# First part of a four-batch layer written out per batch over four shared PSUM pairs

## The edit

The loop of the first part is gone and each batch's steps are functions called in one written order for all four batches. The eight banks are four pairs; the list FRONT says which pair every piece of work takes, and take_front waits until the piece that had the pair has been read. The transposes, projections, chunk states and mixing of batches 2 and 3 stand ahead of the q and k projections of batches 0 and 1. Chunk states, scans and mixing are done in halves of eight groups. The normalisation of the mixed rows goes from DVE to ScalarE (normalise_mixed), and so does the first tap of the convolution. The straight and the rotated projection have a semaphore and a pair each. In the setup, x is transposed first, the decay matrix is filled by ScalarE, w_carry is made behind w_chunk, only the first 128 columns of the constants are loaded ahead of the parameters' wait, and the weight copies of GpSimd come behind its first products. The slots' clearing on ScalarE is spread between the copies of v, and the first staging of the attention comes behind the third slot's clearing.

```diff
...
@@ -442,8 +447,21 @@
 
 
 
-        VC_CREDIT = ROPE_CREDIT = LOW_CREDIT = 1
-        STORED_CREDIT = 16
+        FRONT = [("x", 0, 0), ("setup", 0, 1), ("x", 1, 2), ("b", 0, 3), ("b", 1, 0),
+                 ("u0", 0, 1), ("u1", 0, 2), ("u0", 1, 3), ("u1", 1, 0), ("y", 0, 1), ("y", 1, 2),
+                 ("x", 2, 3), ("b", 2, 0), ("h", 0, 3), ("x", 3, 1), ("u0", 2, 0), ("b", 3, 1),
+                 ("u1", 2, 2), ("u0", 3, 0), ("h", 1, 1), ("u1", 3, 3), ("y", 2, 2), ("y", 3, 1),
+                 ("q", 0, 0), ("qr", 0, 3), ("k", 0, 0), ("h", 2, 2), ("kr", 0, 3), ("v", 0, 1),
+                 ("q", 1, 0), ("qr", 1, 2), ("k", 1, 3), ("h", 3, 1), ("kr", 1, 0), ("v", 1, 2),
+                 ("q", 2, 1), ("qr", 2, 3), ("k", 2, 0), ("kr", 2, 2), ("q", 3, 1), ("qr", 3, 3),
+                 ("k", 3, 0), ("kr", 3, 2), ("v", 2, 1), ("v", 3, 3)]
+        FRONT_AT = {(what, m): 2 * pair for what, m, pair in FRONT}
+        FRONT_BEFORE = {}
+        for i, (what, m, pair) in enumerate(FRONT):
+            earlier = [u[:2] for u in FRONT[:i] if u[2] == pair]
+            if earlier:
+                FRONT_BEFORE[what, m] = earlier[-1]
+
...
         def _(sp):
             for dst, src in (
-                (cst[:, :], const[:, 0:C_COS]), (small[:, :], const[:, C_DS:C_ALL]),
                 (lg_d[:, :], log_a), (cw_d[:, :], c_w),
                 (lg_g[:, :], log_a.rearrange("(g e) s -> g (e s)", e=8)),
                 (cw_g[:, :], c_w.rearrange("(g e) s -> g (e s)", e=8)),
-                (bw_s[:, :], b_w), (d_one[:, :], d_vec.rearrange("(o d) -> o d", o=1).broadcast_to([P, D])),
+                (bw_s[:, :], b_w), (cst[:, 0:P], const[:, 0:P]), (small[:, :], const[:, C_DS:C_ALL]), (d_one[:, :], d_vec.rearrange("(o d) -> o d", o=1).broadcast_to([P, D])),
             ):
                 sp.dma_start(dst, src).then_inc(s_params, 16)
...
-                (w_qkv[:, :], attn_w), (cos[:, :], const[:, C_COS:C_COS + T]),
+                (cst[:, P:C_COS], const[:, P:C_COS]), (w_qkv[:, :], attn_w), (cos[:, :], const[:, C_COS:C_COS + T]),
                 (sin[:, :], const[:, C_SIN:C_SIN + T]),
                 (w_proj[:, :], proj_w), (w_router[:, :], router_w),
...
+            def take_front(what, m):
+
+                if (what, m) not in FRONT_BEFORE:
+                    return
+                was, b = FRONT_BEFORE[what, m]
+                u, i = b % 2, b // 2
+                if was == "x":
                     pe.wait_ge(s_xTa[u], i + 1)
                     pe.wait_ge(s_xTd[u], i + 1)
-                    pe.wait_ge(s_rope[u], 2 * i + ROPE_CREDIT)
-                    for j in range(CH):
-
-                        last = mm(ps[:, 4 * u + 2, 0:P], b_pad[:, 112 - S * j:240 - S * j], xT[u][:, j, :],
-                                  start=(j == 0), stop=(j == CH - 1))
-                    last.then_inc(s_bt[u], 1)
+                elif was == "setup":
+                    pe.wait_ge(s_set_dve, 2)
+                elif was == "b":
+                    pe.wait_ge(s_btc[u], i + 1)
+                elif was == "u0":
+                    pe.wait_ge(s_scan[u], 2 * i + 1)
+                elif was == "u1":
+                    pe.wait_ge(s_scan[u], 2 * i + 2)
+                elif was == "y":
+                    pe.wait_ge(s_no[u], i + 1)
+                elif was == "h":
+                    pe.wait_ge(s_hT[u], i + 1)
+                elif was in ("q", "k"):
+                    pe.wait_ge(s_cos[was == "k"], b + 1)
+                elif was in ("qr", "kr"):
+                    pe.wait_ge(s_sin[was == "kr"], b + 1)
...
+            def chunk_states(h, m):
+                u, i, at = m % 2, m // 2, FRONT_AT[f"u{h}", m]
...
-                        y = ps[:, 4 * u + h, :]
-                        mm(y, bt[u][:, :], w_chunk[:, 8 * h:8 * h + 8, :, :].rearrange("p g r e -> p (g r e)"),
-                           start=True, stop=False, skip_group_check=True)
-                        mm(y, ident, xt[u][:, :, :].rearrange("p r (g e) -> p g r e", e=8)[:, 8 * h:8 * h + 8, :, :],
-                           start=False, stop=False, skip_group_check=True)
-                        for g in range(8):
-                            last = mm(y[:, 64 * g:64 * g + 64], hs[u][:, (8 * h + g) * P:(8 * h + g + 1) * P],
-                                      w_carry[:, 8 * h + g, :, :].rearrange("p r e -> p (r e)"),
-                                      start=False, stop=True, skip_group_check=True)
+                pe.wait_ge(s_btc[u], i + 1)
+                take_front(f"u{h}", m)
+                for g in range(8):
+                    c = 8 * (8 * h + g)
+
+                    last = mm(ps[:, at + g // 4, (g % 4) * P:(g % 4 + 1) * P],
+                              w_state[:, c:c + 8, :].rearrange("p d s -> p (d s)"), bt[u][:, :],
+                              start=(g % 4 == 0), stop=True, skip_group_check=True)
+                last.then_inc(s_u[u], 1)
+
+            def mix(h, m):
+                u, i, at = m % 2, m // 2, FRONT_AT["y", m]
+                pe.wait_ge(s_set_dve, 4)
+                pe.wait_ge(s_scan[u], 2 * i + h + 1)
+                pe.wait_ge(s_xd[u], i + 1)
+                if h == 0:
+                    take_front("y", m)
+
+                y = ps[:, at + h, :]
+                mm(y, bt[u][:, :], w_chunk[:, 8 * h:8 * h + 8, :, :].rearrange("p g r e -> p (g r e)"),
+                   start=True, stop=False, skip_group_check=True)
+                mm(y, ident, xt[u][:, :, :].rearrange("p r (g e) -> p g r e", e=8)[:, 8 * h:8 * h + 8, :, :],
+                   start=False, stop=False, skip_group_check=True)
+                for g in range(8):
+                    last = mm(y[:, 64 * g:64 * g + 64], hs[u][:, (8 * h + g) * P:(8 * h + g + 1) * P],
+                              w_carry[:, 8 * h + g, :, :].rearrange("p r e -> p (r e)"),
+                              start=False, stop=True, skip_group_check=True)
+                if h == 1:
                     last.then_inc(s_y[u], 1)
...
+                last.then_inc(s_v[u], 1)
+
+            turn_x(0)
+            turn_parameters()
+            turn_x(1)
+            project_inputs(0)
+            project_inputs(1)
+            chunk_states(0, 0)
+            chunk_states(1, 0)
+            chunk_states(0, 1)
+            chunk_states(1, 1)
+            mix(0, 0)
+            mix(1, 0)
+            mix(0, 1)
+            turn_x(2)
+            mix(1, 1)
+            project_inputs(2)
+            turn_hz(0)
+            turn_x(3)
+            chunk_states(0, 2)
+            project_inputs(3)
+            chunk_states(1, 2)
+            chunk_states(0, 3)
+            turn_hz(1)
+            chunk_states(1, 3)
+            mix(0, 2)
+            mix(1, 2)
+            mix(0, 3)
+            mix(1, 3)
+            pe.wait_ge(s_set_pool, 2)
+            pe.wait_ge(s_weights, 16 * 11)
+            project_qk("q", 0)
+            project_qk("qr", 0)
+            project_qk("k", 0)
+            turn_hz(2)
+            project_qk("kr", 0)
+            project_v(0)
+            project_qk("q", 1)
+            project_qk("qr", 1)
+            project_qk("k", 1)
+            turn_hz(3)
+            project_qk("kr", 1)
+            project_v(1)
+            for m in (2, 3):
+                for what in ("q", "qr", "k", "kr"):
+                    project_qk(what, m)
+            project_v(2)
+            project_v(3)
+
+
+            pe.wait_ge(s_cos[1], NB)
+            pe.wait_ge(s_sin[1], NB)
...
+            def normalise_mixed(m):
+                u, i = m % 2, m // 2
+                act.wait_ge(s_nb[u], i + 1)
+                y = banks(FRONT_AT["y", m], 2).rearrange("p (g r e) -> p r g e", r=CH, e=8)
+                for r in range(CH):
+                    last = A(x1[:, m, r, :].rearrange("p (g e) -> p g e", e=8), y[:, r, :, :], ACT.Identity,
+                             scale=sc[u][:, 1, r:r + 1], bias=sc[u][:, 6, r:r + 1])
+                last.then_inc(s_no[u], 1)
+
...
+            def first_tap(m):
+                u, i = m % 2, m // 2
+                act.wait_ge(s_hT[u], i + 1)
+                if i > 0:
+                    act.wait_ge(s_v[u], i)
+                A(hc[u][:, :], hT[u][:, 0:T], ACT.Copy, scale=vecs[:, 4:5]).then_inc(s_tap[u], 1)
+
...
+            def clear_slots(g):
+
+                act.wait_ge(s_y[0], 2)
+                act.wait_ge(s_y[1], 2)
+                A(qs[g][:, :, :], cos[:, :].unsqueeze(1).broadcast_to([P, 2, T]), ACT.Identity, scale=0.0)
+                A(ks[g][:, :, :], cos[:, :].unsqueeze(1).broadcast_to([P, 2, T]), ACT.Identity, scale=0.0,
+                  bias=con(C_ONE, 1)).then_inc(s_clear, 1)
...
+            deviation(0, 0)
+            deviation(0, 1)
+            copy_x(2)
+            normalise_mixed(0)
+            deviation(1, 0)
+            deviation(1, 1)
+            copy_x(3)
+            normalise_mixed(1)
+            turn_rows(0)
+            first_tap(0)
+            turn_rows(1)
+            first_tap(1)
```

(242 more changed lines are left out.)

278 lines of the change are left out of this document (87 added, 191 removed).

## The computation

```python
def mixer(x, log_A_diag, B_w, C_w, D_vec):       # a convolution over the sequence, by FFT in the reference
    A_bar = jnp.exp(-jnp.exp(log_A_diag))
    B_t = jnp.einsum('bld,sd->bls', x, B_w)
    kernel = A_bar[..., None] ** jnp.arange(L)
    ...
    y = jnp.einsum('bdsl,ds->bld', conv, C_w)
    return y + D_vec[None, None, :] * x

x = L0_attn_x                                     # (4, 1024, 128)
x = _layernorm(x + mixer(x, ...))
# attention: h = layernorm(x) * ln1_w + ln1_b; causal 3-tap convolution of h per channel; q, k, v = h @ attn_w;
# q * cos + rotate_half(q) * sin (k likewise); causal softmax over 16 heads of 8; @ proj_w
x = x + _attn(x, ...)
x = x + _moe(x, ...)                              # 4 experts of 512, the one with the highest logit
x = _layernorm(x_before_the_two + x)
```

## Baseline

| what | value |
|---|---|
| time, three runs | 880.70, 883.93, 885.78 us, median 883.93 |
| the profiled execution | 883.53 us, its span 881.5 us |
| PE busy | 744.4 us (84%) |
| DVE busy | 613.5 us (70%) |
| ACT busy | 420.4 us (48%) |
| POOL busy | 163.4 us (19%) |
| chain that ended last | PE 67%, DVE 19%, issue 6%, ACT 3% |
| q_parts and k_parts stores | 16 of 512 KB |

### One profiled run, no edit

How to read it: one execution, slowest core, us unless ns; L and a number is a source line. 1 busy time by engine, 2 the same in 40 slices (tenths; PEclk the granted TensorE clock), 3 DMA queues, 4 the chain that set the end, 5 groups by cost and what they waited for, 6 DMA issues and landing times.

```text
span 881.5 us, 16478 instructions
## 1 busy us (share of the span) xinstructions
PE 744.4 (84%) x6104; PEld 432.5 (49%) x6104; DVE 613.5 (70%) x1428; ACT 420.4 (48%) x582; POOL 163.4 (19%) x158
## 2 busy tenths in 40 slices
PE   2667885798999999999999999999999841999992
PEld 1643662445455544644554545454544331566661
DVE  4667477687888888697787796787793242376675
ACT  2111103602676666666566656566657810455550
POOL 4203402310000000202013202022211313023333
PEclk9787997855999999999999999899999955999997
DMA  4011401543066311221222320321000202312200
GB/s 138 1 48 53 138 0 30 174 131 50 2 122 111 63 24 32 52 36 18 51 42 61 51 48 7 50 55 47 2 3 2 74 0 78 90 32 73 67 20 24
DMA packets 21898, 46.30 MB, mean 53 GB/s; under 512 B 5545, under 2 KB 14684, under 8 KB 19776
## 3 DMA queue, kind: packets, MB, share of 16 engines
q1 hardware_dynamic: 18912, 37.94, 19.0%
q0 software_dynamic: 2656, 6.31, 2.1%
q10 hardware_dynamic: 256, 1.05, 0.4%
HBM read 28.62 MB, written 15.95 MB: 51 GB/s over the span
## 4 chain that ended last, share of the span: by engine, by line
PE 67%; DVE 19%; issue 6%; ACT 3%; POOL 2%; DMA 1%; SPq 1%; POOLq 0%; DVEq 0%; ACTq 0%
PE ps L763 14%; PE ps L833 13%; PE ps L992 7%; PE ps L806 7%; DVE mx L1363 6%; PE ps L636 6%; PE ps L710 4%; DVE mxb L1363 4%; PE ps L1011 3%; PE ps L773 3%; PE ps L880 2%; PE ps L813 2%; DVE hc L1321 2%; PE ps L669 1%; PE ps L896 1%
## 5 line engine op out<-in xcount | busy, mean ns | idle before, releaser
L1144 ACT ACTIVATE pT<-ps 128x1024 f32<-128x1024 f32 (+1 forms) x320 | 283.0, 938 | 145.0 <-PE ps L813 101.4
L1363 DVE TENSOR_REDUCE mx<-ps 128x1 f32<-128x512 f32 (+2 forms) x448 | 266.2, 647 | 76.8 <-PE ps L763 44.9
L763 PE MATMUL ps<-ks,qs 64*128 64x512 f32 (+3 forms) x768 | 215.1, 444 | 21.6 <-DVE mx L1363 14.5
L763 PEld LDWEIGHTS ps<-ks,qs 64*128 64x128 f32 x768 | 101.7, 196 | 161.0 <-DVE mx L1363 103.2
L833 PE MATMUL ps<-pT,vs 128*32 128x512 f32 (+3 forms) x1536 | 160.5, 506 | 0.2 <-ACT oT L1100 0.2
L806 PE MATMUL ps<-qs,ks 64*128 64x512 f32 (+3 forms) x768 | 125.4, 391 | 5.0 <-ACT turned_c L1125 1.7
L1363 DVE TENSOR_REDUCE mxb<-ps 128x2 f32<-128x256 f32 (+2 forms) x192 | 106.8, 598 | 15.6 <-PE ps L773 11.2
L806 PEld LDWEIGHTS ps<-qs,ks 64*128 64x128 f32 x768 | 69.5, 191 | 17.5 <-ACT pT L1144 9.2
L1694 POOL COPY vs<-v_all 128x288 f32<-128x288 f32 x16 | 7.3, 462 | 361.3 <-PE ps L833 361.2
L992 PE MATMUL ps<-w_exp,hT_t 128*128 x140 | 67.6, 606 | 1.5 <-ACT hT_t L1183 1.5
L773 PE MATMUL ps<-eye_b,mask_k 64*128 64x64 bf16 (+1 forms) x768 | 68.8, 210 | 0.0
(11 more groups left out here) (206 smaller groups left out, 816.1 us busy)
## 6 DMA issues: line engine op xcount, KB each, us to landing
qs<-q_parts SPq DMA_DIRECT2D x60, 128.0 KB
ks<-k_parts SPq DMA_DIRECT2D x120, 64.0 KB
h_row<-h_sorted SPq DMA_DIRECT2D x35, 128.5 KB, 2.1
q_parts<-part SPq DMA_DIRECT2D x8, 512.0 KB
k_parts<-part SPq DMA_DIRECT2D x8, 512.0 KB
xt<-in_L_attn_x_dram SPq DMA_DIRECT2D x4, 512.0 KB, 4.5
w_exp<-in_L_ffn_expert_wv_dram SPq DMA_DIRECT2D x4, 512.0 KB, 8.7
w_exp<-n_L_ffn_expert_proj_dram SPq DMA_DIRECT2D x4, 256.0 KB, 9.5
```

What stands on the lines that cost most here:

```text
L763: last = mm(ps[:, ring_bank(n, 2 * k + r), a * nk:(a + 1) * nk], qs[g][rows(h, KZ), h // 2, t * P:(t + 1) * P], ks[g][rows(h, KZ), h // 2, ...
L1144: A(pT[k % 4][:, 0:w].rearrange("p (r q) -> p r q", r=2), ps[:, pair:pair + 2, 0:w // 2], ACT.Exp, scale=SCALE).then_inc(s_ex, 1)
L1363: V.tensor_reduce(to[:, heads[0] % 2, at:at + m, col], ps[:, ring_bank(n, idx), 0:m * nk].rearrange("p (h k) -> p h k", h=m), AX_X, ALU.ma ...
```

## Measured

Change in run time: -5.1%.

| | before | after |
|---|---|---|
| time, median (lowest to highest) | 883.72 us (880.70 to 885.78) | 839.21 us (837.34 to 839.33) |
| the profiled execution, its span | 883.53 us, 881.5 us | 839.33 us, 837.5 us |
| first attention score matmul | 173.75 us | 128.01 us |
| from there to the end of the span | 707.75 us | 709.5 us |

The ratio is 0.9494, with a 95% interval from 0.9463 to 0.9525. The first part became 45.7 us shorter and the rest 1.8 us longer; that is the 44 us between the two spans.

What follows compares the result with a forecast made beforehand. The order bounds the first part: its chain alternates between PE and DVE, neither full. The first part ends 46 us earlier, near 128 us; less 3 us for handovers, 884 - 43 = 841 us, range 828 to 860 us.

Steps and rivals of the forecast that it cites:

- the first moments: Statistics of the first normalisation: to come near 37 us, at 50.44 us before, as PE projects during the setup.
- the row products and the first tap: Work DVE loses in the first part: 10.5 us of row products for four batches, 3 us of convolution tap.
- Mixing of batches 2 and 3: In the first part: to end near 75 us, with normalising beside it.
- the last stretch: From about 75 us to the first part's end near 128 us: about 47 us, plus some 4 us of GpSimd contention.
- GpSimd's contention: Behind the mixing, in the first part: some 4 us more, on top of about 47 us.
- its 47: Behind the mixing: eight turns of 4.4 us, 35 us, with two convolutions and waits about 47 us.
- The 3 us taken off: Deducted from the first part's gain of 46 us, for handovers that fit worse.
- the placing: First part's pieces put in the new order with old durations: it ends near 128 us, 46 us earlier.

## Afterwards

### Why the prediction was right

A turn here is the three products and the cut of the high part with which DVE finishes q or k of one batch; there are eight.

- **What bounds the first part.** The prediction said that no engine is full there and that the order of the work, going back and forth between PE and DVE, is what takes the time. The runs show this. With everything of the change kept, but batches 2 and 3 begun only behind batches 0 and 1, the kernel took 861.8 us against 839.2 us, and its attention started at 150.79 instead of 128.01 us. That is the main cause of the measured outcome: mixing batches 2 and 3 while 0 and 1 are normalised gives 22.8 of the 45.7 us that the first part became shorter. Without it PE waits 26.8 us for the convolved rows.
- **The setup.** The prediction placed the first moments, the statistics of the first normalisation, near 37 us instead of at 50.4 us; they started at 34.2 us. With the setup put back the kernel took 849.6 us, and the attention started 9.75 us later. This is the second cause. It gives 14.1 us at the first moments, and 4.3 us of this are lost on the way in these two traces. About 2.2 us of the loss is one small product of DVE that lasted 2.32 instead of 0.16 us beside a GpSimd product, and about 1.2 us are slower v projections at the end.
- **What is left.** The difference between the old kernel and the one with batches 2 and 3 behind is 23.0 us; 15.4 us of it is there at the first moments (50.44 against 35.02 us), and 7.5 us comes later. It is not in PE's waits behind the first moments, which add up to 34.0 us in the old kernel and 33.4 us in the other: 8.0 us for DVE to read the banks of q are gone, and the waits for the convolved rows are 7.7 us longer. The same q and k matmuls took 45.3 us in the one and 39.0 us in the other. Which part of the change did this is open; the bank pairs were not undone alone.
- **DVE's load.** The prediction took 13.5 us off DVE for the row products and the first tap, and said that about 98 us would remain; 98.3 us did. ScalarE got 14.6 us where it said some 13. The agreement is partly chance: DVE's work on the three setup matrices fell from 12.9 to 8.0 us, and four new small products (2.8 us) and instructions stretched beside GpSimd (3.5 us) came in, none of which the prediction counted. It did not say either how little of the load lies on the path. With the row products back on DVE the kernel took 837.6 us, no difference that the times can tell; the attention started 0.9 us later and DVE's last cut came 2.0 us later. DVE has gaps from 50 to 75 us, where PE is full, and with the row products back the small products and the stretching are gone, so that DVE's busy time grew by 3.35 us only. The same waits for stores, 5.5 us in sum, stand in both.
- **The sum.** Mixing of batches 2 and 3 was to end near 75 us and ended at 73.6 us; the first part was to end near 128 us and ended at 128.0 us. The make-up of the last stretch was partly off. The prediction had about 4 us for GpSimd's contention and nothing for the stores. Measured from 75 us on: the second and third taps of two batches took 4.59 and 4.58 us instead of 2.6, as in the old trace, which are these 4 us; one cut took 2.27 instead of 0.69 us beside GpSimd, which makes 5.5; and DVE's cuts waited 5.5 us in sum for stores of the parts, where before none waited. The prediction had put about 7 us of its 47 down to waits that it did not name; 4.4 us passed between the last mixing and the first turn (73.6 to 78.0 us), so that waits and contention came to 15 us instead of 11. The earlier end of the mixing gave back 1.4 us of it, the attention started 0.6 us ahead of the end of the last cut, and the prediction's own terms add up to 126 us where it said 128. That these misses cancel to a tenth of a us is luck.
- **The 3 us taken off.** They were for handovers between pairs that fit worse. None was lost in the first part against the placing; the attention and what follows took 709.5 instead of 707.75 us. The forecast of 841 us was 1.8 us above the measured median.

The store waits have a cause that a run separates in part. The first loads for the attention run on ScalarE's queue beside the stores. With these loads moved behind the last copy of v, DVE's cuts waited 2.9 us in sum for stores instead of 5.5 us, and the cut that had waited 4.28 us did not wait. DVE's last cut came at 122.7 instead of 127.9 us, but 2.6 us of this were there at the first turn already, before the code differs. The attention then waited for the loads until 136.0 us and the kernel took 848.4 us. Starting the loads from another engine than the stores did not keep them apart. The Trainium skill, DMA: Bandwidth & Descriptors, section Issuing engines are not separate DMA queues, says that transfers started by different engines run on the same 16 DMA engines and interleave; the trace agrees, with a cut's wait of 4.28 us beside the loads and none on the same cut with the loads moved.

### What to carry to other kernels

When two engines are each about two thirds busy in a stage and the chain alternates between them, more work in flight pays and lighter instructions may not: here the order was worth 22.8 us, and 10.6 us of VectorE work moved away was worth 0.9 us at the stage's end, and under 4 us at its first turn by either trace. Before such a move is costed, ask what the other engine needs in its place: here four small products on VectorE that took 2.8 us. Place the pieces of the new order one by one with the durations of the old trace; that gave the end of the stage within a microsecond, though by misses of up to 4 us that cancelled. Then ask what the faster stage will meet, above all the transfers that release its buffers: no cut waited for a store before, and afterwards they waited 5.5 us. And look whether two traces agree where their code does, before a shift between them is put down to an edit: here they differed by 2.6 us at the first turn.

### What the runs showed of the hardware

A short VectorE instruction with SBUF operands can last as long as the GpSimd product beside it. One on 128x8 elements took 2.32 us when it began 0.05 us behind a GpSimd product of 2.35 us, and 0.16 us in another execution of the same code, in which it began 0.01 us ahead of it; this pair of traces is all that shows the order of starting to matter. The eight w_chunk products took 6.34 us with GpSimd products of 4.69 us beside them and 2.19 us with GpSimd idle. Products that read PSUM and one SBUF tensor were not held. The changed kernel, w_chunk with GpSimd idle, then a product from PSUM beside a low part:

```profile
19.91 2.19 DVE L1488 SCALAR_TENSOR_TENSOR w_chunk<-pi,small,cT 128x128 f32<-128x128 f32 x8
...
83.82 1.21 DVE L1457 TENSOR_TENSOR tq<-ps,cos 128x1024 f32<-128x1024 f32 x1
83.97 2.37 POOL L1851 TENSOR_TENSOR part<-tq,part 128x1024 f32<-128x1024 f32 x1 [0.63 <-DVE part L1466]
```

The Trainium skill, GPSIMD Engine Reference, section Specifications, says that GpSimd's SBUF interfaces are shared with VectorE, and that they contend with instructions of VectorE that have two SBUF inputs or run in a two-port mode. The trace agrees: the products with two SBUF inputs stretch, and 1.21 us for one from PSUM is what it takes alone. A cut, with one SBUF input, took 2.27 instead of 0.69 us once; no run here shows its mode.

The granted clock differs between runs of the same code. In the attention, in a stretch of 36 us that begins 221 us behind its first matmul, the changed kernel had 0.91 and the kernel with the row products on DVE 1.00:

```profile
349.01:385.01 36.00, 34.46 (x337) 18.46 (x325) 26.09 (x56) 21.32 (x28) 7.18 (x10) 0.91 0.22 40
```

```profile
349.88:385.88 36.00, 33.86 (x367) 18.74 (x359) 27.99 (x60) 22.95 (x31) 7.17 (x10) 1.00 0.23 41
```

A second stretch of 36 us, 351 us behind that matmul, shows the same two values. The attention and the experts took 709.5 us in the one and 704.3 us in the other, with the same instructions; how much of the 5.2 us the two stretches explain was not worked out. A difference of some microseconds between two spans is therefore no evidence on the first part; the start of the attention is better, and even that moves with the 2 us of the held product. In the first part itself the matmuls of q and k took 31.1 us (15.3 and 15.8) after and 45.3 us (26.0 and 19.3) before. The granted clock of the stage was 0.95 after and 0.84 before, and of the 27.2 us that PE waited ahead of q and k matmuls before, 6.1 us were left. So part of what the new order gave came as faster matmuls and not as shorter waits.
